# Two 64 KB hop operands, and what shares their space, change places in SBUF

## The chip, the cores and the metric

The kernel runs on one NeuronCore of a Trainium2 chip. The metric is the time of one execution on the device, in microseconds. The profile's engines are TensorE (PE, its weight loads PEld), VectorE (DVE), ScalarE (ACT), GpSimd (POOL) and SyncE (SP). A line such as L974 is a line of the kernel before.

## What is computed

Two layers of a graph network over 8 batches of 2048 nodes with 128 features, with one 2048 x 2048 adjacency matrix:

```python
# layer 0: h = relu(layernorm(x)), then two hops over A, and one projection of all of them
x1 = einsum('bnf,nw->bwf', h, A)
x2 = 2.0 * einsum('bnf,nw->bwf', x1, A) - h
x = x + relu(concat(h, x1, x2, x1, x2) @ Theta1 + bias)
# layer 1: h = relu(layernorm(x)), attention where A > 0
h = einsum('bnf,fo->bno', relu(layernorm(x)), w)
e = leaky_relu(h @ a_src [:, :, None] + h @ a_dst [:, None, :], 0.2)
x = x + einsum('bij,bjo->bio', softmax(where(A > 0, e, -inf)), h)
```

## The kernel before

**Layer 0** moves the projection ahead of the hops, so that what the hops multiply with A is 128 features wide. It works on two halves of four batches (`half`); a row of a hop operand is 4 x 128 = 512 float32 wide. `z` holds the operand of hop 1 for the whole half and `u` that of hop 2; each is `[128, 2, 16, 512]`, 64 KB in every partition: 16 tiles of 512 columns as a high part (`z_hi`, `u_hi`, the first 32 KB) and as a low part (`z_lo`, `u_lo`). The adjacency comes in chunks `a_raw` of 4 x 128 columns, which ScalarE rounds to `a_hi` (L460) and VectorE completes to `a_lo` (L637). For each of 16 output tiles `w` of a hop, `chunk` (L974 to L976) issues for each of 16 row tiles three matmuls with 512 moving columns: `a_hi` with the high part, `a_hi` with the low part, `a_lo` with the high part. Hop 1 moves `z`, hop 2 moves `u`:

```python
hi, lo = (u_hi, u_lo) if hop else (z_hi, z_lo)
```

That makes 16 x 16 x 3 = 768 matmuls per hop and half: 1536 that move `z` and 1536 that move `u`. The weights (the stationary operand) are the same two tiles in both. The results of hop 1 are written to `u` (L654, L656). In hop 1 of the first half, transposes of the mask (L1040) stand between the chunks; in hop 2, the projections and transposes of the tile before (L934, L945, L953) do.

**Layer 1** takes the eight batches one after another. Each batch has 16 weight tiles of 2048 columns (`wt`, four slots), made by VectorE at L741 from `s_b` (in `z_st` or `a_raw`), `rq` and the transposed mask `mt`. TensorE multiplies them with `g` at L989: `g0` for even batches, `g1` for odd ones. A float32 matmul of layer 1 has two records in the trace, 4096 in all. `x1_t` holds two batches of the residual, which SyncE loads from DRAM, VectorE adds to, and GpSimd stores (SyncE for the last batch, in three parts, L377).

**Space.** SBUF tensors are placed in the order in which they are declared, at multiples of 32 bytes. `mt` is a view of `z`, whose contents layer 1 no longer needs. `u` is declared in a `with` that closes at once, so that `wt`, `x1_t`, `g1` and `scaled` take its space; together they are 32768 + 16384 + 8320 + 8192 = 65664 bytes, 128 more than `u`. The order of the instructions on each engine, and the waits, are written out by hand and don't depend on the places.

Of the kernel before, what the change touches and what calls it, by code (L numbers as in the profile page):

```python
# [24 lines left out]
F32R = mybir.dt.float32r  # L25
BF16 = mybir.dt.bfloat16
# [6 lines left out]
P = 128  # L33
B, N, D = 8, 2048, 128
HB = B // 2
W = HB * D
NT = N // P
# [4 lines left out]
NW = 4  # L42
# [4 lines left out]
GE = D + 2  # L47
# [19 lines left out]
def layers(nc, wide, x, adj, theta, bias, gw, a_src, a_dst, z_dram, mt_dram, x1_dram, g_dram, ds_dram, pad_dram, out):  # L67
# [15 lines left out]
    with ctx:  # L83
        def sb(name, shape, dt=F32):
            return ctx.enter_context(nc.sbuf_tensor(name, shape, dt))

        def sem(name):
            return ctx.enter_context(nc.semaphore(name))


        z = sb("z", [P, 2, NT, W], F32R)
        z_hi, z_lo = z[:, 0], z[:, 1]
        a_raw = sb("a_raw", [P, Q, KQ * P])
        a_hi = sb("a_hi", [P, Q, KQ, P], F32R)
        a_lo = sb("a_lo", [P, Q, KQ, P], F32R)
# [32 lines left out]
        g0 = sb("g0", [P, NT, GE])  # L128
        s_b = [z_st[:, :, :, :].rearrange("p a e w -> p (a e w)"),
               a_raw[:, :, :].rearrange("p q c -> p (q c)")]  # L130
        mt = z[:, :, :, :].rearrange("p a t w -> p (a t w)").bitcast(BF16).rearrange("p (k n) -> p k n", k=NT)
        dm = sb("dm", [P, 2, 7])
        span = sb("span", [P, 2])
        rq = sb("rq", [P, 2, 2, NT])
        pad = sb("pad_zeros", [DMA, D])
        rden = sb("rden", [P, NT])
        with nc.sbuf_tensor("u", [P, 2, NT, W], F32R) as u:
            u_hi, u_lo = u[:, 0], u[:, 1]

        wt = sb("wt", [P, NW, N])  # L140
        x1_t = sb("x1_t", [P, 2, NT, D])
        g1 = sb("g1", [P, NT, GE])
        scaled = sb("scaled", [P, NT, D])
        x1 = [x1_t[:, e] for e in range(2)]
        g = [g0[:, :, :], g1[:, :, :]]

# [1110 lines left out]
def build(nc, x, adj, theta, bias, gw, a_src, a_dst, out):  # L1257

    pad_dram = nc.dram_tensor("pad", (2, DMA, D), F32).ap()
    z_dram = nc.dram_tensor("z_scratch", (2, 2, NT, P, W), F32).ap()  # L1260
    mt_dram = nc.dram_tensor("mask_scratch", (NT, P, N), BF16).ap()
    x1_dram = nc.dram_tensor("x1_scratch", (2, NT, P, W), F32).ap()
    g_dram = nc.dram_tensor("g_scratch", (2, NT, P, HB * GE), F32).ap()
    ds_dram = nc.dram_tensor("ds_scratch", (2, 2 * HB * NT, P), F32).ap()
    with nc.sbuf_tensor("wide", [P, 1], I32) as wide:
        layers(nc, wide, x, adj, theta, bias, gw, a_src, a_dst, z_dram, mt_dram, x1_dram, g_dram, ds_dram, pad_dram, out)
        layer1_wide(nc, wide, adj, x1_dram, g_dram, ds_dram, out)
# [16 lines left out]
```

How the kernel before makes its waits and increments, by code:

```python
def wait_alone(eng, sem, value, passed):  # L54
    eng.wait_ge(sem, value)
    eng.sem_inc(passed, 1)
# [2 lines left out]
def wait(eng, sem, value):  # L61
    if not isinstance(value, int) or value > 0:
        eng.wait_ge(sem, value)
# [214 lines left out]
            def load(half, k, e, seq):  # L279
                sp.wait_ge(batch_out, (half * HB + k) + 1)
                load_gs(half, k, e)
                sp.wait_ge(stored[e], seq * DMA + DMA)
                sp.dma_start(x1[e], x1_v[half, k]).then_inc(x1_in[e], DMA)
# [25 lines left out]
                def hop2(i, s):  # L312
                    w = i * 2 + s
                    if half == 0:
                        if isinstance(i, int) and i == 0:
                            sp.wait_ge(h_ready, NT + 2)
                        else:
                            wait_alone(sp, h_ready, i * 4 + (2 * s + NT - 1), passed)
                        sp.dma_start(xt[:, s], x_v[1, w]).then_inc(x_in[s], DMA)
                    if not is_last(w, 1):
                        chunks(tile_no(half, 1, w) + 1, w + 1)
                    elif half == 0:
                        chunks(tile_no(1, 0, 0), 0)
                    z_tile(half, 1, w, s)
                    if isinstance(i, int) and i == 0:
                        sp.wait_ge(h_ready, job_c(0, NT - 2 + s) + 3 if half else NT + 2)
                        wait(sp, x1_out[s], half * (NT // 2 * DMA))
                    else:
                        wait_alone(sp, h_ready, i * 2 + (3 * NT + s + 1) if half else i * 4 + (NT + 2 * s), passed)
```

## Time and profile before

| | |
|---|---|
| median of 3 runs | 1380.06 us (1378.0, 1380.06, 1380.24) |
| profiled execution: span from the first to the last instruction | 1377.2 us |
| PE busy | 1341.3 us, 97% |
| PEld busy | 1191.4 us, 87% |
| DVE busy | 809.5 us, 59% |
| ACT busy | 436.1 us, 32% |
| POOL busy | 120.8 us, 9% |
| mean granted TensorE clock | 0.995 |

The profiled execution has a span of its own; the time of that execution beside the span is not listed, so the median is set against it: 1380.06 - 1377.2 = 2.9 us lie around the span. Busy time is a union of an engine's instructions; a matmul's record overlaps the next one's, so that the pace of a stream is read from the distance of two starts, not from a duration.

### The profile page before, as it was taken

Reading aid. Unit: us, or ns where it says so; the run is one execution under the profiler, and the core shown is the slowest. Engines: PE = TensorE matmul, PEld = TensorE weight load, DVE = VectorE, ACT = ScalarE, POOL = GpSimd, SP = SyncE. Lnnn points to the kernel's source line nnn. Section 1 sums busy time; section 2 is a strip of 40 time slices with the busy share of each in tenths; the row PEclk is TensorE's granted clock in tenths of the full one; section 3 lists DMA queues with packets and bytes.
Section 4 is the critical chain, followed back from the end, with each engine's and each line's share of the span. In section 5 each row is a group of like instructions: output and inputs, shape, how many; then the busy total and the mean of one; then the engine's idle time right before and its main releaser. Section 6 shows DMA issues by size and latency. Waiting matters only on the chain. (4 is left out here: it accounts for less than half of the span.)

```text
span 1377.2 us, 25618 instructions
## 1 busy us (share of the span) xinstructions
PE 1341.3 (97%) x8709; PEld 1191.4 (87%) x8709; DVE 809.5 (59%) x1585; ACT 436.1 (32%) x935; POOL 120.8 (9%) x220
## 2 busy tenths in 40 slices
PE   5899999999999999999989999999999999999997
PEld 5887777788888888888868888899999999999997
DVE  4844444455556554343344455478777877777774
ACT  5843333345555553222233433310120101201011
POOL 1221111101111110000000000010000000000000
PEclk9999999999999999999999999999999999999999
DMA  5564554555556544344546766640303303033001
GB/s 150 185 202 150 154 155 149 161 175 185 178 188 194 179 163 153 122 122 121 177 128 203 222 215 199 209 164 1 123 23 101 112 11 123 10 112 99 24 32 31
DMA packets 233370, 185.99 MB, mean 135 GB/s; under 512 B 10416, under 2 KB 210000, under 8 KB 232304
## 3 DMA queue, kind: packets, MB, share of 16 engines
q1 hardware_dynamic: 217984, 135.88, 33.0%
q0 software_dynamic: 15344, 49.57, 9.6%
q8 instruction: 23, 0.38, 0.1%
q14 instruction: 19, 0.16, 0.0%
HBM read 134.81 MB, written 50.61 MB: 135 GB/s over the span
## 5 line engine op out<-in xcount | busy, mean ns | idle before, releaser
L989 PE MATMUL ps<-g,wt 128*128 128x129 f32 (+1 forms) x4096 | 462.0, 276 | 0.0
L989 PEld LDWEIGHTS ps<-g,wt 128*128 128x128 f32 x4096 | 460.2, 192 | 1.7 <-DVE wt L741 0.2
L637 DVE TENSOR_TENSOR a_lo<-a_raw,a_hi 128x512 fp32r<-128x512 f32 x256 | 176.3, 690 | 277.2 <-ACT a_hi L460 276.4
L460 ACT ACTIVATE a_hi<-a_raw 128x512 fp32r<-128x512 f32 x256 | 160.6, 630 | 427.6 <-PE ps L976 416.4
L974 PE MATMUL ps<-u,a_hi 128*128 128x512 f32 x512 | 209.8, 410 | 6.0 <-DVE a_lo L637 5.2
L974 PE MATMUL ps<-z,a_hi 128*128 128x512 f32 x512 | 205.1, 401 | 0.0
L976 PE MATMUL ps<-u,a_lo 128*128 128x512 f32 x512 | 202.9, 396 | 0.0
L975 PE MATMUL ps<-u,a_hi 128*128 128x512 f32 x512 | 202.4, 395 | 0.0
L975 PE MATMUL ps<-z,a_hi 128*128 128x512 f32 x512 | 199.6, 390 | 0.0
L976 PE MATMUL ps<-z,a_lo 128*128 128x512 f32 x512 | 199.4, 390 | 0.0
L741 DVE SCALAR_TENSOR_TENSOR wt<-a_raw,rq,z 128x2048 f32<-128x2048 f32 x64 | 149.4, 2350 | 41.3 <-PE ps L989 41.3
L741 DVE SCALAR_TENSOR_TENSOR wt<-z_st,rq,z 128x2048 f32<-128x2048 f32 x64 | 149.2, 2349 | 35.3 <-PE ps L989 34.6
L481 ACT ACTIVATE h<-xt,nmr,rstd 128x128 f32<-128x128 f32 x256 | 105.5, 483 | 45.8 <-DVE nmr L676 45.8
L974 PEld LDWEIGHTS ps<-u,a_hi 128*128 128x128 f32 x512 | 96.8, 189 | 26.1 <-issue 5.6
L976 PEld LDWEIGHTS ps<-u,a_lo 128*128 128x128 f32 x512 | 96.5, 189 | 23.8
L975 PEld LDWEIGHTS ps<-u,a_hi 128*128 128x128 f32 x512 | 96.8, 189 | 20.1
L976 PEld LDWEIGHTS ps<-z,a_lo 128*128 128x128 f32 x512 | 96.1, 188 | 20.3
L975 PEld LDWEIGHTS ps<-z,a_hi 128*128 128x128 f32 x512 | 96.4, 188 | 17.8
L974 PEld LDWEIGHTS ps<-z,a_hi 128*128 128x128 f32 x512 | 96.3, 188 | 17.6
L616 ACT ACTIVATE scaled<-ps,rden 128x128 f32<-128x128 f32 x128 | 33.9, 415 | 202.0 <-DVE rden L763 202.0
L945 PE MATMUL ps<-t_cat,ht 128*128 128x128 f32 x768 | 95.6, 283 | 1.4 <-ACT ht L489 0.9
L945 PEld LDWEIGHTS ps<-t_cat,ht 128*128 128x128 f32 x768 | 93.1, 199 | 4.5 <-ACT ht L489 2.3
(81 smaller groups left out, 838.7 us busy)
## 6 DMA issues: line engine op xcount, KB each, us to landing
a_raw<-in_adj SPq DMA_DIRECT2D x256, 256.0 KB, 2.7
xt<-in_x SPq DMA_DIRECT2D x64, 256.0 KB, 4.1
z_scratch<-z_st POOLq DMA_DIRECT2D x64, 256.0 KB, 2.6
zin<-z_scratch SPq DMA_DIRECT2D x64, 256.0 KB, 2.8
g_scratch<-g_st POOLq DMA_DIRECT2D x32, 260.0 KB, 2.4
g<-g_scratch SPq DMA_DIRECT2D x8, 1040.0 KB, 6.9
mask_scratch<-mask_t POOLq DMA_DIRECT2D x64, 128.0 KB, 2.3
x_scratch<-xt POOLq DMA_DIRECT2D x32, 256.0 KB, 4.4
```

Source lines behind the costliest of these rows:

```text
L460: nc.scalar.activation(a_hi[:, q].rearrange("p k c -> p (k c)"), a_raw[:, q, :], ACT.Copy).then_inc(hi_ready, 1)
L481: done = nc.scalar.activation(h[:, s, D * b:D * (b + 1)], xt[:, slot, b, :], ACT.Relu, bias=nmr[:, st, b:b + 1], scale=rstd[:, st, b:b + 1])
L616: last = nc.scalar.activation(scaled[:, t, :], ps[:, k, col:col + D], ACT.Copy, scale=rden[:, t:t + 1])
L637: nc.vector.tensor_tensor(a_lo[:, q].rearrange("p k c -> p (k c)"), a_raw[:, q, :], a_hi[:, q].rearrange("p k c -> p (k c)").bitcast(F32), ...
L741: nc.vector.scalar_tensor_tensor(wt[:, u, :], s_b[e], rq[:, e, 0, bass.ds(jj * NW + u, 1)], mt[:, jj * NW + u, :], ALU.max, ALU.mult).then ...
L945: last = nc.tensor.matmul(ps[:, bank, D * b:D * (b + 1)], h_t, t_cat[:, m, :], start=True, stop=True)
L974: nc.tensor.matmul(acc[s], a_hi[:, q, kk, :], hi[:, k, :], start=k == 0, stop=False)
L975: nc.tensor.matmul(acc[s], a_hi[:, q, kk, :], lo[:, k, :], start=False, stop=False)
L976: last = nc.tensor.matmul(acc[s], a_lo[:, q, kk, :], hi[:, k, :], start=False, stop=k == NT - 1)
L989: last = nc.tensor.matmul(ps[:, t // PER, col:col + GC], wt[:, u, P * t:P * (t + 1)], g[e][:, jj * NW + u, 0:GC], start=opens, stop=True, ...
```

## The change

`z` and `mt` are declared last, and `u` with its four successors first. Nothing else is edited; the instructions of every engine stand in the same order with the same waits before and after.

```diff
-        z = sb("z", [P, 2, NT, W], F32R)
-        z_hi, z_lo = z[:, 0], z[:, 1]
+        with nc.sbuf_tensor("u", [P, 2, NT, W], F32R) as u:
+            u_hi, u_lo = u[:, 0], u[:, 1]
+
+        wt = sb("wt", [P, NW, N])
+        x1_t = sb("x1_t", [P, 2, NT, D])
+        g1 = sb("g1", [P, NT, GE])
+        scaled = sb("scaled", [P, NT, D])
         a_raw = sb("a_raw", [P, Q, KQ * P])
...
-        mt = z[:, :, :, :].rearrange("p a t w -> p (a t w)").bitcast(BF16).rearrange("p (k n) -> p k n", k=NT)
         dm = sb("dm", [P, 2, 7])
...
-        with nc.sbuf_tensor("u", [P, 2, NT, W], F32R) as u:
-            u_hi, u_lo = u[:, 0], u[:, 1]
-
-        wt = sb("wt", [P, NW, N])
-        x1_t = sb("x1_t", [P, 2, NT, D])
-        g1 = sb("g1", [P, NT, GE])
-        scaled = sb("scaled", [P, NT, D])
+        z = sb("z", [P, 2, NT, W], F32R)
+        z_hi, z_lo = z[:, 0], z[:, 1]
+        mt = z[:, :, :, :].rearrange("p a t w -> p (a t w)").bitcast(BF16).rearrange("p (k n) -> p k n", k=NT)
```

The places, as the two built programs assign them (byte within the partition, and what is left of it by 256 and by 64):

```text
tensor            before  mod 256  mod 64     after  mod 256  mod 64
z, mt              16544      160      32    162176      128       0
u, wt             162048        0       0     16544      160      32
x1_t              194816        0       0     49312      160      32
g1                211200        0       0     65696      160      32
scaled            219520      128       0     74016       32      32
a_raw              82080      160      32     82208       32      32
a_hi               90272      160      32     90400       32      32
a_lo               98464      160      32     98592       32      32
ht                118944      160      32    119072       32      32
z_st              131232      160      32    131360       32      32
t_cat             149440      192       0    149568       64       0
w_ext             151488      192       0    151616       64       0
g0                152800      224      32    152928       96      32
```

Everything declared between the two blocks moves up by 128 bytes.

## Rows read from the trace of the kernel before

**Rows 1.** The page: span, busy time, and PE with its clock in 40 slices.

```profile
span 1377.2 us, 25618 instructions
...
PE 1341.3 (97%) x8709; PEld 1191.4 (87%) x8709; DVE 809.5 (59%) x1585; ACT 436.1 (32%) x935; POOL 120.8 (9%) x220
...
PE   5899999999999999999989999999999999999997
```

**Rows 2.** The windows: hop 1, hop 2, hop 1, hop 2, layer 1.

```profile
76.50:271.50 195.00, 194.04 (x1026) 151.17 (x1024) 89.75 (x171) 71.56 (x128) 35.53 (x66) 1.00 0.52 160
272.70:518.00 245.30, 245.30 (x1362) 209.57 (x1363) 139.96 (x494) 125.72 (x278) 32.37 (x60) 1.00 0.56 180
522.70:699.50 176.80, 176.11 (x785) 145.79 (x784) 71.66 (x121) 43.05 (x70) 2.68 (x5) 1.00 0.46 141
699.50:905.00 205.50, 200.30 (x944) 163.88 (x943) 106.47 (x312) 78.17 (x157) 16.22 (x30) 0.98 0.61 193
905.70:1370.00 464.30, 463.52 (x4110) 461.54 (x4109) 347.62 (x266) 58.69 (x160) 15.94 (x21) 1.00 0.21 68
```

**Rows 3.** PE's waits: releaser, us in total, times, longest.

```profile
PE ps L934 <- ACT h L481: 17.7, 2, 14.3
PE ps L974 <- DVE a_lo L637: 5.2, 1, 5.2
```

**Rows 4.** The tiles z and u: matmul durations, ns min/median/max.

```profile
L975 PE MATMUL ps<-z,a_hi x512: 387/389/397, 76.8 to 698.9; 128*128 128x512 f32 x171
...
L975 PE MATMUL ps<-u,a_hi x512: 392/394/628, 273.0 to 904.2; 128*128 128x512 f32 x171
```

**Rows 5.** Timeline of PE in hop 1, second half; 42 matmuls from first to last.

```profile
600.08 0.39 PE L974 MATMUL ps<-z,a_hi 128*128 128x512 f32 x1
600.30 0.39 PE L975 MATMUL ps<-z,a_hi 128*128 128x512 f32 x1
600.53 0.39 PE L976 MATMUL ps<-z,a_lo 128*128 128x512 f32 x1
...
609.60 0.39 PE L974 MATMUL ps<-z,a_hi 128*128 128x512 f32 x1
```

**Rows 6.** Timeline of PE in hop 2, second half; 30 matmuls from first to last.

```profile
831.10 0.40 PE L974 MATMUL ps<-u,a_hi 128*128 128x512 f32 x1
831.34 0.39 PE L975 MATMUL ps<-u,a_hi 128*128 128x512 f32 x1
831.57 0.39 PE L976 MATMUL ps<-u,a_lo 128*128 128x512 f32 x1
...
838.10 0.40 PE L974 MATMUL ps<-u,a_hi 128*128 128x512 f32 x1
```

**Rows 7.** Timeline of PE in hop 2 while the granted clock is 0.5.

```profile
716.92 0.63 PE L976 MATMUL ps<-u,a_lo 128*128 128x512 f32 x1
717.34 0.63 PE L974 MATMUL ps<-u,a_hi 128*128 128x512 f32 x1
...
718.62 0.63 PE L974 MATMUL ps<-u,a_hi 128*128 128x512 f32 x1
```

**Rows 8.** Windows of tile g: L989 in an even, an odd batch (PE, PEld, DVE, ACT).

```profile
1030.00:1075.00 45.00, 45.00 (x405) 45.00 (x404) 2.55 (x3) 0.87 (x3) 1.00 0.31 94
1090.00:1135.00 45.00, 45.00 (x406) 45.00 (x405) 2.55 (x3) 0.87 (x3) 1.00 0.25 83
```

**Rows 9.** Timeline of PE, other float32 matmuls, merged.

```profile
439.79 0.83 PE L953 MATMUL ps<-w_ext,ht 128*128 128x130 f32 x6
...
443.70 2.50 PE L945 MATMUL ps<-t_cat,ht 128*128 128x128 f32 x21
```

**Rows 10.** Groups by line and shape: mean ns, and what ended idle time.

```profile
L989 PEld LDWEIGHTS ps<-g,wt 128*128 128x128 f32 x4096 | 460.2, 192 | 1.7 <-DVE wt L741 0.2 <-issue 0.2 <-DVE total L647 0.2
...
L741 DVE SCALAR_TENSOR_TENSOR wt<-a_raw,rq,z 128x2048 f32<-128x2048 f32 x64 | 149.4, 2350 | 41.3 <-PE ps L989 41.3
L741 DVE SCALAR_TENSOR_TENSOR wt<-z_st,rq,z 128x2048 f32<-128x2048 f32 x64 | 149.2, 2349 | 35.3 <-PE ps L989 34.6 <-issue 0.7
...
L953 PE MATMUL ps<-w_ext,ht 128*128 128x130 f32 x256 | 34.0, 276 | 1.4 <-ACT ht L489 1.4
```

**Rows 11.** DMA issues of batches 6 (g0), 7 (g1), then the end.

```profile
g<-g_scratch SPq DMA_DIRECT2D x1, 1040.0 KB, 7.3
out<-x_t POOLq DMA_DIRECT2D x1, 1024.0 KB, 11.0
...
g<-g_scratch SPq DMA_DIRECT2D x1, 1040.0 KB, 5.8
...
out<-x_t SPq DMA_DIRECT2D x1, 256.0 KB, 2.4
```

## Prediction

> **What bounds the kernel now.** I read the page first, then the windows by stage, then PE's waits, and then the timeline of the longest matmul streams. PE is busy for 1341.3 of 1377.2 us, and its row of the 40 slices is 9 from the third slice to the last but one [rows 1]. By stage it is busy for 194.0 of 195.0, 245.3 of 245.3, 176.1 of 176.8, 200.3 of 205.5 and 463.5 of 464.3 us [rows 2]. Its longest waits are two of 17.7 us together (14.3 of them before its first instruction) and one of 5.2 us at the start of the second half's hop 2 [rows 3]. So TensorE sets the end everywhere between the first 40 us and the last 7 us, and the change can only move the time through the pace of TensorE's streams, or at the two edges.
>
> The instructions and their order are the same, so that nothing is added, removed or moved on any engine. What is left is whether the place of a tile changes how long an instruction on it takes. Therefore I compare streams of the same shape on tiles in different places.
>
> **Hops: the one place where the trace shows a difference.** In hop 1 the starts of L974 at 600.08 and 609.60 lie 42 matmuls apart [rows 5]: 9.52 / 42 = 226.7 ns each. In hop 2 those at 831.10 and 838.10 lie 30 apart [rows 6]: 7.00 / 30 = 233.3 ns each. The durations say the same, 389 against 394 ns at the median of 512 [rows 4]. The two streams have the same three matmuls, the same weights, the same 512 columns and the same clock. They differ in the moving tile: z at 16544 or u at 162048. Where the clock is granted at 0.5, three matmuls on u take 718.62 - 717.34 = 1.28 us, 427 ns each [rows 7], which is 512 columns at 1.2 GHz with nothing over. At the full clock 512 columns are 213 ns, so z costs 13 ns over that and u costs 20. A cost that is there at 2.4 GHz and gone at 1.2 looks like the feeding of the array, and not like work inside it. That makes the place of the moving tile the natural cause, but this trace can't separate the place from the hop.
>
> I take it that the 6.7 ns belong to the place. The change puts u where z was, to the byte, and z 128 bytes above where u was:
> - hop 2, 1536 matmuls on u: -1536 x 6.67 = -10.2 us. The dozen or so at the half clock gain nothing, which is 0.1 us; matmuls next to another stream may gain less.
> - hop 1, 1536 matmuls on z: +1536 x 6.67 = +10.2 us.
>
> The sum is 0. The bounds come from the same rows: each of the two terms can be 0 or 10.2, so the hops together can give anything from -10.2 to +10.2 us. I take the middle since place is the only thing in which the streams differ besides the hop, and both explanations give 0. By the distance of its weights, too, z would stand after the change exactly as u stood before it (162176 - 90400 = 162048 - 90272 = 71776). ScalarE and VectorE follow TensorE in both hops (DVE is busy 71.7 of 176.8 us in hop 1 and 106.5 of 205.5 in hop 2 [rows 2]), so a hop that runs 5 us faster or slower per half creates no new wait: of the 10.9 us that an output tile of hop 1 takes (48 x 226.7 ns), DVE needs 71.7 / 16 = 4.5.
>
> **Layer 1.** Its weights come from wt, which moves from 162048 to 16544, and every odd batch moves g1, which goes from 211200 to 65696. The odd batch already shows what a moving tile high up costs here: 406 records in 45.00 us on g1 against 405 on g0 [rows 8], 111 ns either way. Nor do the columns matter: 21 records of 128 columns lie in 2.50 us and 6 of 130 in 0.83 [rows 9]; less the last record's 0.27 us (276 ns in [rows 10]), 2.23 / 20 = 111 ns and 0.56 / 5 = 112 ns. Both of these streams take their weights from ht at 118944, a multiple of 32 but not of 64, where wt is a multiple of 256. So neither the height nor the alignment of either operand shows in this kind of matmul, and PEld is as busy as PE (461.5 of 463.5 us [rows 2]), with 192 ns for a load [rows 10]: the weight load sets the pace. I take 0. The bounds: the same 6.67 ns on each of 4096 records would be 27.3 us, with no row for it, since none here loads weights from below 82 KB.
>
> **VectorE, ScalarE and the DMAs.** L741 takes 2350 ns with a_raw and 2349 with z_st [rows 10], 49 KB apart; it waits for PE before nearly every group, 76.6 us of idle in all that the same rows give to L989 and issue, so even 100 ns more on each of 128 instructions (12.8 us) would lie in that cover. It would need 76.6 / 128 = 0.6 us more each to reach PE. x1_t and g1 lose a start at a multiple of 256 bytes. g0 has none today and g1 has one; their loads land after 7.3 and 5.8 us [rows 11], in stretches with other traffic. Were the 1.5 us due to the start, it would be 1.5 in a batch of 58 us. A store of 1 MB lands after 11.0 us, also in 58. Only the last part, of 256 KB and 2.4 us, stands on the end: I take +0.2 us, bounds 0 and 2.4 x (7.3 / 5.8 - 1) = +0.6.
>
> The Trainium skill has a rule on this ("DMA: Bandwidth & Descriptors", section "How a descriptor splits into AXI transactions"): a transaction starts at a multiple of 256 B, and bytes fetched below the descriptor's start still cost beats. As an estimate from that page, a 512 B piece that starts at 160 would be 21 beats instead of 16, and the last 2.4 us would grow by up to 0.7. The two g loads point the same way, 7.3 against 5.8 us, but not by themselves.
>
> **The edges.** The 14.3 us before the first instruction of PE are the loads of x and the first normalisation, in tiles that move by 128 bytes. I take 0, within 0.5 us either way. The wait of 5.2 us and the fall of the clock after it sit behind a chain of GpSimd and VectorE on small tiles and stay.
>
> **Sum.** 1377.2 + 0 (hops) + 0 (layer 1) + 0.2 (end) = 1377.4 of span; with the 2.9 us around it, 1380.3.
>
> **The rivals.**
> - **The place does nothing.** The 6.7 ns belong to hop 2 itself. For it: z and u stand in different stages, and no tile is moved from both places. Against it: no instruction of chunk differs. The time is the same, 1380.3; the durations tell it apart, as they would stay at 389 for z and 394 for u. "SBUF — State Buffer" of the Trainium skill (section "Who interferes with whom") speaks for this rival: PE has two read ports of its own, and PE and ACT never wait on anyone. By that rule neither hop moves. Against the rule, the trace has one stream of two that is 6.7 ns slower at an even pace, with no other engine tied to it.
> - **Both hops fast.** What is slow is the exact start of u, a multiple of 256, and not the height. After the change no hop operand starts there (160 and 128). Hop 2 gains 10.2 us and hop 1 loses nothing: 1380.1 - 10.2 = 1369.8. For it: z's start, 160, is equal by 256 to that of its weights, u's was not. Against it: z then starts at a multiple of 64 as u did. It decides if z stays at 227 ns.
> - **Both hops slow** (the other side). What makes z fast is that z and its weights a_hi and a_lo start at the same byte within 256 (160 and 160). After the change u stands at 160 and its weights at 32. If any offset between the two costs the 6.7 ns, u keeps its 233 ns and z takes them on: 1380.1 + 10.2 = 1390.3. For it: the pairs 160/160 fast and 0/160 slow are all that the trace has. Against it: 128 apart is the same by 64 and by 128, as before. It decides if the starts of L974 in hop 2 stay 0.70 us apart.
> - **Layer 1's weight loads slow down** from their new place: up to 1380.1 + 27.3 = 1407.
>
> **How the numbers follow.** Swap of the costs 0.50, place without effect 0.18, both fast 0.12, both slow 0.11, layer 1 slower 0.03, something unseen (head, DMA, clock) 0.06, a third of it each way and a third within 2.8 us. A measurement of this kernel tells a change from none at about 0.2%, 2.8 us. Of the first two cases I give 0.62 to within that, 0.03 to each side: neither term of the swap is known to better than a fifth, and the runs spread over 2.2 us. So same 0.62 + 0.02 = 0.64, faster 0.03 + 0.12 + 0.02 = 0.17, slower 0.03 + 0.11 + 0.03 + 0.02 = 0.19. The likeliest case alone has 1377.5 to 1383. To hold 8 in 10 the range must reach one of the two other cases; it goes down to that of both hops fast: 1369 to 1384.
>
> **What would show it.** In the trace after: the distance of L974's starts in hop 2 of the second half, 0.68 us for three matmuls; in hop 1, 0.70; the medians 389 for u and 394 for z; hop 1 of the second half near 182 us instead of 176.8, hop 2 near 200.5 instead of 205.5; L989 at 405 records in 45 us; L741 at 2350 ns. The prediction is wrong if hop 1 and hop 2 don't change by opposite amounts, or if the 111 ns of layer 1 move.

## The result, and the profile after

The changed kernel is slower: 1389.22 us median (1387.93 to 1389.73, 4 runs) against 1379.68 (1378.0 to 1380.24, 4 runs), a ratio of 1.0071 with a 95% interval from 1.0057 to 1.0085. Forecast were 1380.3 us, in a range of 1369 to 1384. The profiled execution took 1389.12 us; its span is 1387.4, 1.7 us less. The forecast added 2.9 us around the span, because it set the median against the span of another execution.

The page of the changed kernel, with the lines that answer to [rows 1]:

```profile
span 1387.4 us, 25618 instructions
...
PE 1349.3 (97%) x8709; PEld 1191.7 (86%) x8709; DVE 810.4 (58%) x1585; ACT 436.5 (31%) x935; POOL 120.6 (9%) x220
...
PE   4899999999999999999989999999999999999997
```

The span is 10.2 us longer and PE is busy for 8.0 us more. The same five stages by windows (hop 1, hop 2, hop 1, hop 2, layer 1; PE, PEld, DVE, ACT, POOL busy, clock, DMA), which answer to [rows 2]:

```profile
77.90:276.40 198.50, 198.03 (x1026) 151.08 (x1024) 90.25 (x171) 71.65 (x128) 35.56 (x66) 1.00 0.50 157
277.60:522.40 244.80, 244.76 (x1362) 209.82 (x1363) 139.91 (x494) 125.78 (x278) 32.38 (x60) 1.00 0.56 180
527.10:708.90 181.80, 181.11 (x785) 145.75 (x784) 72.66 (x121) 42.98 (x70) 2.69 (x5) 1.00 0.45 138
708.90:914.60 205.70, 199.98 (x945) 164.62 (x944) 106.44 (x312) 78.31 (x157) 16.23 (x30) 0.98 0.60 193
915.30:1379.70 464.40, 463.50 (x4110) 461.52 (x4109) 347.34 (x266) 58.60 (x159) 15.95 (x21) 1.00 0.22 68
```

Hop 1 of the first half takes 198.5 us for 195.0 before, hop 1 of the second half 181.8 for 176.8: together 8.5 us more, with the same number of instructions. Hop 2 takes 244.8 for 245.3 and 205.7 for 205.5: nothing came back. Layer 1 is at 464.4 for 464.3. The rest of the 10.2 us is 1.4 at the head (hop 1 starts at 77.9 instead of 76.5) and 0.5 behind layer 1, 0.4 of it in the last store. PE's longest waits, as in [rows 3]:

```profile
PE ps L934 <- ACT h L481: 18.6, 2, 15.7
PE ps L974 <- DVE a_lo L637: 5.7, 1, 5.7
```

The wait of 5.2 us is now 5.7, and the first one 1.4 us longer (15.7 for 14.3). The profiled executions of the experiments below begin hop 1 anywhere from 75.2 us (e4) to 78.3 (e6), so I take this for how the head varies; no run shows whether the places have a part in it. The matmul rows of z and of u (durations, ns min/median/max), as in [rows 4]:

```profile
L975 PE MATMUL ps<-z,a_hi x512: 392/394/400, 78.2 to 708.3; 128*128 128x512 f32 x171
```

```profile
L975 PE MATMUL ps<-u,a_hi x512: 387/393/628, 278.0 to 913.8; 128*128 128x512 f32 x171
```

z went from 389 to 394, as the forecast had it; u went from 394 only to 393 and not to 389. The timeline of PE in hop 1 of the second half, 27 matmuls from first to last, answers to [rows 5]:

```profile
600.32 0.39 PE L974 MATMUL ps<-z,a_hi 128*128 128x512 f32 x1
600.55 0.40 PE L975 MATMUL ps<-z,a_hi 128*128 128x512 f32 x1
600.79 0.39 PE L976 MATMUL ps<-z,a_lo 128*128 128x512 f32 x1
...
606.62 0.39 PE L974 MATMUL ps<-z,a_hi 128*128 128x512 f32 x1
```

(606.62 - 600.32) / 9 = 0.700 us for three matmuls, where [rows 5] gave 0.680. In hop 2, 12 matmuls from first to last, as in [rows 6]:

```profile
831.92 0.39 PE L974 MATMUL ps<-u,a_hi 128*128 128x512 f32 x1
...
832.61 0.40 PE L974 MATMUL ps<-u,a_hi 128*128 128x512 f32 x1
...
834.71 0.39 PE L974 MATMUL ps<-u,a_hi 128*128 128x512 f32 x1
```

(834.71 - 831.92) / 4 = 0.698 us, where [rows 6] gave 0.700. The starts are no longer evenly spaced (0.69 from the first to the second row), but the pace is the same within 1 ns per matmul.

### The profile page after: what moved, and what is told of

Same layout as the page of the kernel before. It is cut to its first block and busy times, and to the rows that moved or that the text cites. A ratio compares the mean times of both kernels' runs of the same rounds, so it can differ in the third digit from the quotient of the medians.

```text
span 1387.4 us, 25618 instructions
## 1 busy us (share of the span) xinstructions
PE 1349.3 (97%) x8709; PEld 1191.7 (86%) x8709; DVE 810.4 (58%) x1585; ACT 436.5 (31%) x935; POOL 120.6 (9%) x220
## 5 line engine op out<-in xcount | busy, mean ns | idle before, releaser
L989 PE MATMUL ps<-g,wt 128*128 128x129 f32 (+1 forms) x4096 | 462.0, 276 | 0.2 <-DVE wt L741 0.2
L989 PEld LDWEIGHTS ps<-g,wt 128*128 128x128 f32 x4096 | 460.2, 192 | 1.9 <-DVE wt L741 0.4
L974 PE MATMUL ps<-u,a_hi 128*128 128x512 f32 x512 | 209.3, 409 | 6.5 <-DVE a_lo L637 5.7
L974 PE MATMUL ps<-z,a_hi 128*128 128x512 f32 x512 | 207.0, 404 | 0.0
L975 PE MATMUL ps<-z,a_hi 128*128 128x512 f32 x512 | 202.9, 396 | 0.0
L976 PE MATMUL ps<-u,a_lo 128*128 128x512 f32 x512 | 202.8, 396 | 0.0
L975 PE MATMUL ps<-u,a_hi 128*128 128x512 f32 x512 | 202.6, 396 | 0.0
L976 PE MATMUL ps<-z,a_lo 128*128 128x512 f32 x512 | 202.4, 395 | 0.0
L741 DVE SCALAR_TENSOR_TENSOR wt<-a_raw,rq,z 128x2048 f32<-128x2048 f32 x64 | 149.3, 2349 | 41.4 <-PE ps L989 41.4
L741 DVE SCALAR_TENSOR_TENSOR wt<-z_st,rq,z 128x2048 f32<-128x2048 f32 x64 | 149.1, 2348 | 35.6 <-PE ps L989 34.9
L974 PEld LDWEIGHTS ps<-u,a_hi 128*128 128x128 f32 x512 | 97.1, 190 | 26.4 <-issue 6.1
L976 PEld LDWEIGHTS ps<-u,a_lo 128*128 128x128 f32 x512 | 96.8, 189 | 22.9
L976 PEld LDWEIGHTS ps<-z,a_lo 128*128 128x128 f32 x512 | 96.1, 188 | 22.6
L974 PEld LDWEIGHTS ps<-z,a_hi 128*128 128x128 f32 x512 | 96.3, 188 | 21.2
L975 PEld LDWEIGHTS ps<-u,a_hi 128*128 128x128 f32 x512 | 97.1, 190 | 19.5
L975 PEld LDWEIGHTS ps<-z,a_hi 128*128 128x128 f32 x512 | 96.4, 188 | 20.3
```

The lines of the kernel that those rows point to most:

```text
L741: nc.vector.scalar_tensor_tensor(wt[:, u, :], s_b[e], rq[:, e, 0, bass.ds(jj * NW + u, 1)], mt[:, jj * NW + u, :], ALU.max, ALU.mult).then ...
L974: nc.tensor.matmul(acc[s], a_hi[:, q, kk, :], hi[:, k, :], start=k == 0, stop=False)
L975: nc.tensor.matmul(acc[s], a_hi[:, q, kk, :], lo[:, k, :], start=False, stop=False)
L976: last = nc.tensor.matmul(acc[s], a_lo[:, q, kk, :], hi[:, k, :], start=False, stop=k == NT - 1)
L989: last = nc.tensor.matmul(ps[:, t // PER, col:col + GC], wt[:, u, P * t:P * (t + 1)], g[e][:, jj * NW + u, 0:GC], start=opens, stop=True, ...
```

## The experiments

The forecast named this outcome as a rival: what made z fast would be that it starts at the same byte within 256 as its weights a_hi and a_lo. All experiments place unused space between declarations; the instructions and their order stay the same. "Offset" is the start of the moving tile less that of a_hi, by 256 bytes.

**e1: u in step, nothing else moved.**

```diff
         rden = sb("rden", [P, NT])
+        sb("pad_last", [P, 104])
         with nc.sbuf_tensor("u", [P, 2, NT, W], F32R) as u:
```

> The kernel before with 416 bytes of unused space ahead of u, so that u (and wt, x1_t, g1, scaled with it) starts at 162464: the same byte within 512 as its weights a_hi and a_lo. z and the weights stay. Theory A (the offset between the moving tile and its weights, by 512 bytes, sets the pace; 0 is fast): hop 2 goes to 0.68 us for three matmuls, the kernel gains 1536 x 6.67 = 10.2 us, to about 1369.5, ratio 0.993. Theory B (hop 2 is slow by itself at any place, hop 1 was fast only low in SBUF): 0.70 us, no change, 1379.7. Theory C (the height of the tile sets the pace): no change either, since u stays high.

Measured: 1373.08 us against 1380.03, ratio 0.9952 (0.9936 to 0.9969). The first of three matmuls (L975 here) in hop 2 of the second half, on the timeline, 30 matmuls apart:

```profile
825.45 0.39 PE L975 MATMUL ps<-u,a_hi 128*128 128x512 f32 x1
...
832.25 0.39 PE L975 MATMUL ps<-u,a_hi 128*128 128x512 f32 x1
```

(832.25 - 825.45) / 10 = 0.680 us. u is as fast as z at the same height at which it was slow, so hop 2 is not slow by itself, nor is a place high in SBUF. That excludes Theories B and C. The gain is 7 us and not 10.2. From the first to the last start on u, the two hops 2 took 241.5 and 201.1 us, for 244.9 and 205.1 before: 3.4 and 4.0 less, where 5.1 each were expected. Many of the matmuls just behind a projection or transpose come unevenly in e1 too (225 to 236 ns apart), and those further on at 227.

**e2: the change, with both in step.**

```diff
         scaled = sb("scaled", [P, NT, D])
+        sb("pad_first", [P, 96])
         a_raw = sb("a_raw", [P, Q, KQ * P])
...
         rden = sb("rden", [P, NT])
+        sb("pad_last", [P, 104])
         z = sb("z", [P, 2, NT, W], F32R)
```

> The changed kernel (u low, z high) with 384 bytes of unused space ahead of a_raw and 416 ahead of z, so that both z and u start at the same byte within 512 as the weights. Theory A: both hops at 0.68 us for three matmuls, about 1369.5, ratio 0.993 to before, and 0.986 to the changed kernel. Theory B: hop 2 stays at 0.70 and hop 1, now high, too: 1389, ratio 1.007. Theory C: hop 1 at 0.70 and hop 2 at 0.68, 1379.7, ratio 1.000.

Measured: 1372.55 against 1380.03, ratio 0.9951 (0.9932 to 0.997). Its rows of the second matmul on z and on u:

```profile
L977 PE MATMUL ps<-z,a_hi x512: 389/389/397, 77.5 to 695.7; 128*128 128x512 f32 x171
```

```profile
L977 PE MATMUL ps<-u,a_hi x512: 387/389/628, 273.2 to 897.5; 128*128 128x512 f32 x171
```

Both are at 389 at the median, with u low and z high. The swap itself costs nothing: e1 and e2 have the operands in opposite places and agree within 0.6 us.

**e3: 128 bytes between z and its weights, no operand swapped.**

```diff
         z_hi, z_lo = z[:, 0], z[:, 1]
+        sb("pad_first", [P, 32])
         a_raw = sb("a_raw", [P, Q, KQ * P])
```

> The kernel before with 128 bytes of unused space between z and a_raw: every tile behind z moves by 128 bytes as in the change, but z and u keep their heights. z is then 128 bytes off its weights (384 by 512), u keeps its 96. Theory A: hop 1 slows to about 0.70 us for three matmuls, hop 2 stays; 1379.7 + 10 = 1389.5, ratio 1.007, which would be the whole loss of the change without moving a hop operand. Theories B and C (place or hop): no change, 1379.7, ratio 1.000.

Measured: 1387.91 against 1380.03, ratio 1.006 (1.0043 to 1.0077). This alone is nearly the whole loss of the change. z has not moved at all; its weights have. In hop 1 of the second half, 30 matmuls apart:

```profile
599.91 0.39 PE L975 MATMUL ps<-z,a_hi 128*128 128x512 f32 x1
...
606.88 0.40 PE L975 MATMUL ps<-z,a_hi 128*128 128x512 f32 x1
```

(606.88 - 599.91) / 10 = 0.697 us, the pace of u at the same offset of 128 in the changed kernel.

**e4: u 256 bytes past its weights.**

```diff
         rden = sb("rden", [P, NT])
+        sb("pad_last", [P, 40])
         with nc.sbuf_tensor("u", [P, 2, NT, W], F32R) as u:
```

> The kernel before with 160 bytes of unused space ahead of u: u is 256 bytes off its weights by 512. Theory A with a period of 256 bytes or less: hop 2 at 0.68 us for three matmuls, 1369.5, ratio 0.993. Theory A with a period of 512: 0.70 us or near it, 1379.7. Theories B and C: 0.70 us, 1379.7.

Measured: 1371.98 against 1380.03, ratio 0.9946 (0.993 to 0.9963); hop 2 at 0.680 us for three. The period is 256 bytes or less.

**e5: everything in step at a multiple of 256.**

```diff
+        sb("pad_zero", [P, 24])
         z = sb("z", [P, 2, NT, W], F32R)
...
+        sb("pad_last", [P, 104])
         with nc.sbuf_tensor("u", [P, 2, NT, W], F32R) as u:
```

> The kernel before with 96 bytes of unused space ahead of z and 416 ahead of u: z, a_hi, a_lo and u all start at a multiple of 256 bytes. In every fast stream so far both tiles started at 160 by 256. Theory A (only the offset of the moving tile to its weights counts, by 256 bytes): both hops at 0.68 us for three matmuls, 1372, ratio 0.995. Theory D (the start itself counts: 160 is fast for moving tile and weights, other starts are not): both hops at 0.70, 1390, ratio 1.007.

Measured: 1372.12 against 1379.41, ratio 0.9953 (0.9937 to 0.997), both hops at 0.680. It is the offset and not the start: 0 and 0 is as fast as 160 and 160. Theory D falls.

**e6, e7, e8: other offsets.** The diff is that of e6; in e7 the two numbers are 16 and 120, in e8 24 and 16.

```diff
         z_hi, z_lo = z[:, 0], z[:, 1]
+        sb("pad_first", [P, 8])
...
+        sb("pad_last", [P, 112])
         with nc.sbuf_tensor("u", [P, 2, NT, W], F32R) as u:
```

> The kernel before with 32 bytes of unused space behind z and 448 ahead of u: z is 224 bytes past its weights by 256 (32 short of them), u 32 past. Theory A1 (any offset other than 0 costs some 6 to 7 ns a matmul): both hops at 0.69 to 0.71 us for three. Theory A2 (the cost grows with the distance, 0 at 0 and 7 ns by 96): 32 bytes cost a third, 0.687. Theory A3 (offsets by 64 count in another way than those by 32, since one of them leaves 32-byte pieces out of step): different values for 32 here and 64 in the next kernel.

> The kernel before with 64 bytes behind z and 480 ahead of u: z is 192 bytes past its weights by 256, u 64 past. Theory A1: both hops at 0.69 to 0.71 us for three. Theory A2: 0.693. Theory A3: other values than at 32 and 224.

> The kernel before with 96 bytes behind z and 64 ahead of u: both are 160 bytes past their weights by 256 (96 short of them). Theory A1 and A2: 0.69 to 0.71 us for three in both hops, as 96 past gave 0.700. If z and u differ here at the same offset, the offset alone doesn't set the pace.

Measured, one run each: 1389.01, 1386.24 and 1391.34 us. The paces are in the table below: 32 bytes cost as much as 96, and no offset in steps of 32 but 0 runs at 0.680. That excludes Theory A2. In e8, z and u are alike at the same offset.

In e7, however, u shows two paces at its one offset of 64. In the first output tile of hop 2 of the second half, 24 matmuls apart:

```profile
706.13 0.39 PE L976 MATMUL ps<-u,a_hi 128*128 128x512 f32 x1
...
711.62 0.39 PE L976 MATMUL ps<-u,a_hi 128*128 128x512 f32 x1
```

That is 5.49 / 8 = 0.686 us. In the second output tile, 18 matmuls apart:

```profile
728.69 0.40 PE L976 MATMUL ps<-u,a_hi 128*128 128x512 f32 x1
...
732.89 0.40 PE L976 MATMUL ps<-u,a_hi 128*128 128x512 f32 x1
```

That is 4.20 / 6 = 0.700 us, with the clock granted in full in both. All through hop 2 of the first half the pace is near 0.688, and that hop takes 242.3 us for 244.9 before (first to last start on u); most of what e7 is faster than e6 lies there. So an offset other than 0 always costs time here, but the offset alone doesn't say how much. Theory A1 misses this stream, and Theory A3, by which 64 differs from 32, is not excluded. Why the pace changes at one offset is open.

**e9: a_lo out of step alone.**

```diff
         a_hi = sb("a_hi", [P, Q, KQ, P], F32R)
+        sb("pad_lo", [P, 32])
         a_lo = sb("a_lo", [P, Q, KQ, P], F32R)
...
+        sb("pad_last", [P, 72])
         with nc.sbuf_tensor("u", [P, 2, NT, W], F32R) as u:
```

> The kernel before with 128 bytes of unused space between a_hi and a_lo and 288 ahead of u: z and u start at the byte of a_hi by 256, and a_lo 128 bytes off it. Only one in three weight loads (that of a_lo for L976) is then out of step with the moving tile, and it runs while the matmul of L975 streams. Theory E (a load out of step disturbs the stream that runs beside it): starts of L975 and L976 lie further apart than 227 ns, the other two distances stay; three matmuls take 680 + 20 / 3 = 687 ns in both hops, the kernel 1375. Theory F (a matmul whose own weights came from another offset is slower itself): the distance from L976 to L974 grows instead, with the same sum. If the starting points of the tiles count and not the loads: 0.68 or 0.70.

Measured, one run: 1384.54, and 0.693 us for three in both hops, not 0.687. The three matmuls on z in a stretch of hop 1 of the second half (ns min/median/max; L976, L977 and L978 here are L974, L975 and L976 of the kernel before):

```profile
L976 PE MATMUL ps<-z,a_hi x217: 389/389/389, 539.7 to 689.4; 128*128 128x512 f32 x109
L977 PE MATMUL ps<-z,a_hi x217: 396/396/396, 539.9 to 689.6; 128*128 128x512 f32 x109
...
L978 PE MATMUL ps<-z,a_lo x217: 397/397/397, 540.1 to 689.9; 128*128 128x512 f32 x109
```

Which load runs beside which matmul is read from the timeline:

```profile
616.16 0.40 PE L977 MATMUL ps<-z,a_hi 128*128 128x512 f32 x1
616.16 0.19 PEld L978 LDWEIGHTS ps<-z,a_lo 128*128 128x128 f32 x1
616.39 0.40 PE L978 MATMUL ps<-z,a_lo 128*128 128x512 f32 x1
616.39 0.19 PEld L976 LDWEIGHTS ps<-z,a_hi 128*128 128x128 f32 x1
```

The first matmul has weights and load beside it in step and stays at 389. The second has a_hi as its weights while a_lo is loaded beside it: 396. The third has a_lo as its weights while a_hi is loaded: 397. Theories E and F each named one of the two, and each missed the other.

**e10: 16 bytes short and 8 bytes past.** The diff is against e1.

```diff
-        z = sb("z", [P, 2, NT, W], F32R)
+        z_space = sb("z", [P, 2 * NT * W + 8], F32R)
+        z = z_space[:, 4:4 + 2 * NT * W].rearrange("p (a t w) -> p a t w", a=2, t=NT)
...
-        with nc.sbuf_tensor("u", [P, 2, NT, W], F32R) as u:
+        with nc.sbuf_tensor("u", [P, 2 * NT * W + 8], F32R) as u_space:
+            u = u_space[:, 2:2 + 2 * NT * W].rearrange("p (a t w) -> p a t w", a=2, t=NT)
```

> The kernel e1 (both hops in step) with z moved within its space so that it starts 16 bytes short of its weights by 256, and u 8 bytes past them. Theory A1 (any offset but 0 costs the whole 6 to 7 ns): 0.70 us for three matmuls in both hops, 1390. Theory G (what counts is the same 32-byte or larger piece, a few bytes don't matter): 0.68, 1372.

Measured, one run: 1391.74; 0.710 us for three on z, the slowest of all, and 0.697 on u. A few bytes are enough; Theory G falls.

**e11: the change with only u in step.**

```diff
         scaled = sb("scaled", [P, NT, D])
+        sb("pad_first", [P, 96])
         a_raw = sb("a_raw", [P, Q, KQ * P])
```

> The changed kernel with 384 bytes of unused space ahead of a_raw and nothing else: u starts at the byte of its weights by 256, z stays 96 past them as u was before the change. Theory A (offset of the moving tile to its weights): hop 2 at 0.68 us for three matmuls, hop 1 at 0.70, the kernel at 1380, ratio 1.000: the swap of costs that was forecast, which the change itself missed by these bytes. If something else of the change costs time (the space of wt, x1_t, g1 or mt): above 1381.5.

Measured: 1381.78 against 1379.75, ratio 1.0014 (1.0004 to 1.0024). In hop 2 of the second half, 30 matmuls apart:

```profile
833.58 0.39 PE L975 MATMUL ps<-u,a_hi 128*128 128x512 f32 x1
...
840.38 0.39 PE L975 MATMUL ps<-u,a_hi 128*128 128x512 f32 x1
```

That is 6.80 / 10 = 0.680 us, and in hop 1, 6 apart:

```profile
600.58 0.40 PE L975 MATMUL ps<-z,a_hi 128*128 128x512 f32 x1
...
601.98 0.40 PE L975 MATMUL ps<-z,a_hi 128*128 128x512 f32 x1
```

1.40 / 2 = 0.700 us. This is the swap of the costs that was forecast. The time lies 2.0 us above the kernel before, and 0.3 above the 1381.5 that was set as the sign of a further cost. The trace accounts for about as much: hop 1 loses 8.6 and hop 2 gains 6.8 (the first to the last start on u took 241.4 and 201.8 us, for 244.9 and 205.1), and the last store, whose tile x1_t has moved, takes 0.4 more. The last is such a further cost, and small.

**e12: the mirror of e9, a_hi out of step.**

```diff
+        sb("pad_first", [P, 32])
         a_raw = sb("a_raw", [P, Q, KQ * P])
         a_hi = sb("a_hi", [P, Q, KQ, P], F32R)
+        sb("pad_lo", [P, 32])
...
+        sb("pad_last", [P, 40])
         with nc.sbuf_tensor("u", [P, 2, NT, W], F32R) as u:
```

> The mirror of e9: z and u start at the byte of a_lo by 256, and a_hi is 128 bytes off. In e9 the distance after L974 (own weights and the load beside it in step) was 227 ns, and those after L975 (load beside it out of step) and L976 (own weights out of step) were 233 and 234. If a matmul is slowed when its own weights or those loaded beside it are out of step, here each of the three has one such, and three take 0.70 us. If each of the two loads out of step costs the same 13 ns in sum, the same 0.70 or above. If only one kind (own or beside) counts, two of three are slow, 0.693 as in e9.

Measured, one run: 1388.22, 0.700 us for three. The same stretch as for e9 (L977, L978 and L979 are the three matmuls in order):

```profile
L979 PE MATMUL ps<-z,a_lo x215: 397/397/398, 539.6 to 689.4; 128*128 128x512 f32 x108
L977 PE MATMUL ps<-z,a_hi x215: 393/393/393, 539.9 to 689.7; 128*128 128x512 f32 x108
...
L978 PE MATMUL ps<-z,a_hi x215: 395/395/395, 540.1 to 689.9; 128*128 128x512 f32 x108
```

All three are slow (393, 395, 397), and each has its own weights or the load beside it out of step; the first, at 393, has both. The first reading that was put down for this run holds; so does the second, by which each load out of step costs about the same in sum, since both name 0.70; they are not told apart.

All streams together, second half, in steady stretches (e6 to e10 and e12 are one run each):

| offset by 256 | us for three matmuls | seen on |
|---|---|---|
| 0 | 0.680 | z before; z in e1, e4; u in e1, e4, e11; both in e2, e5 |
| 8 | 0.697 | u in e10 |
| 32 | 0.700 | u in e6 |
| 64 | 0.686 and 0.700 | u in e7 |
| 96 | 0.700 | u before, z after, u in e3, z in e11 |
| 128 | 0.697 to 0.698 | u after, z in e3 |
| 160 | 0.703 | z and u in e8 |
| 192 | 0.700 | z in e7 |
| 224 | 0.700 | z in e6 |
| 240 | 0.710 | z in e10 |
| 0 to a_hi, 128 to a_lo | 0.693 | z and u in e9 |
| 128 to a_hi, 0 to a_lo | 0.700 | z and u in e12 |

## Why the prediction was wrong

**What bounds the kernel** was right: PE is busy for 97% before and after, and the whole difference lies in its streams, the head and the end. Its row of the 40 slices is not 9 throughout, as the prediction reads it: the 21st slice is an 8, where the wait of 5.2 us lies.

**The term that failed is hop 2: -10.2 us, measured -0.3** (245.3 + 205.5 to 244.8 + 205.7). The step behind it said that u would take over z's pace since it takes z's place "to the byte". It did take the place; but in the pair of a moving tile and its weights the other one moved. Because wt, x1_t, g1 and scaled are 128 bytes longer than u, a_hi and a_lo went up by 128 bytes, and the offset of u came to 128 where z had had 0. e3 shows that these 128 bytes cost the 0.017 us for three without any swap, and e11 that with the offset at 0 hop 2 does run at 0.680.

**Hop 1: +10.2, measured +8.5.** The direction and the pace (0.700) were right. The size was off because the 6.67 ns were put on all 1536 matmuls. The first half's hop 1 lost 3.5 us and not 5.1. There, transposes stand between every 12 matmuls, and the first ones behind them come later than 227 ns also in the kernel before. A group of 12 took 2.82 us before and 2.89 after, 67 ns more and not 80: 64 x 67 ns = 4.3 us. Most of the rest is that the first and the third group were held up in the kernel before by 0.5 us more. The note that z would stand to its weights as u had stood (71776 bytes in both) was the right reason, and it should have been applied to u as well: its distance from the weights (73728 bytes for z before, 73856 for u after, 128 more) was not computed in the term, only named in a rival.

**The rivals.** "Both hops slow", with 1390.3 us and a chance of 0.11, is what happened: u keeps its pace and z takes on the slow one, because neither starts at the byte of its weights by 256; its test, the starts of L974 in hop 2 still 0.70 us apart, came out so. The range ended at 1384, so it left this case out. The objection I held against it (128 apart is the same by 64 and by 128) was only an assumption on the period, which e3, e4, e6, e7 and e8 show to be 256 bytes. "Both fast" would have needed the start at a multiple of 256 to be the slow one; e5 starts all tiles there and is fast. "The place does nothing" falls with e1: the same instructions in hop 2 go from 0.700 to 0.680 us with 416 bytes of unused space. For it spoke a rule of the Trainium skill ("SBUF — State Buffer", section "Who interferes with whom"): PE has two independent read ports of its own and never waits on anyone. The runs differ from the independence of the two: in e9 two of three matmuls take 7 and 8 ns more when, of the tiles that they and the loads beside them read, only a_lo has moved. One of the two reads a_hi and is slowed with a_lo loaded beside it.

**Layer 1** was right at 0. The rows of L989 in a stretch of an even and an odd batch, as in [rows 8], and of L741, as in [rows 10]:

```profile
1030.00:1075.00 45.00, 45.00 (x401) 44.82 (x400) 0.26 (x2) 0.87 (x3) 1.00 0.30 94
1095.00:1140.00 45.00, 45.00 (x406) 45.00 (x405) 2.55 (x3) 0.87 (x3) 1.00 0.30 94
```

```profile
L741 DVE SCALAR_TENSOR_TENSOR wt<-a_raw,rq,z 128x2048 f32<-128x2048 f32 x64 | 149.3, 2349 | 41.4 <-PE ps L989 41.4
L741 DVE SCALAR_TENSOR_TENSOR wt<-z_st,rq,z 128x2048 f32<-128x2048 f32 x64 | 149.1, 2348 | 35.6 <-PE ps L989 34.9 <-issue 0.7
```

The second stretch again has 406 records in 45 us. The first has 401, since a batch begins in it (PEld is idle for 0.2 us); the whole stage differs by 0.1 us. L741 stayed at 2349 and 2348 ns.

**The end: +0.2, measured +0.4.** The last store lands after 2.7 us in the changed kernel:

```profile
out<-x_t SPq DMA_DIRECT2D x1, 256.0 KB, 2.7
```

for 2.4 in [rows 11]. In e5, where x1_t starts at a multiple of 256 bytes again, it is back:

```profile
out<-x_t SPq DMA_DIRECT2D x1, 256.0 KB, 2.4
```

All other kernels here have 2.7; their x1_t starts at 32, 128, 160, 192 or 224 by 256. By the Trainium skill ("DMA: Bandwidth & Descriptors", section "How a descriptor splits into AXI transactions") a piece that doesn't start at a multiple of 256 bytes costs more beats. The trace agrees, with 0.36 us of the 0.7 that was estimated as the most.

**The chances.** I gave 0.68 to two cases whose sum is 0, because I counted the ways to explain the gap and not the ways to break the one condition under which a stream had been fast. The trace had a single fast pair (160 and 160) and a single slow one (0 and 160), and the change keeps the fast pair for neither hop: u stands at 160 with its weights at 32, and z at 128 with the same weights.

## What to carry to other kernels

Where each matmul loads its own weights and the stream is bound by TensorE, read the distance of the starts, compare it between stages of the same shape, and look at the places of both operands as a pair: here two tiles at the same byte by 256 gained 3% of every such matmul in a steady stretch, and a few bytes of unused space decided it. A change of declarations moves everything behind it, so list the starts of all tiles before and after, and compute every relation that could matter, not only those of the tiles that are named. The version with the least unused space here is the kernel before with 160 bytes ahead of u (e4, 1371.98 us, ratio 0.9946). e1, e2 and e5 lie within 1.1 us of it, and all four are faster than both kernels, by 0.5% and 1.2%.

## What the runs showed of the hardware

- A stream of 512-column float32r matmuls with a weight load each runs at 226.7 ns per matmul if the moving tile and the weights start at the same byte by 256, and slower at every other offset tried: at 232 to 237 ns at 8, 32, 96, 128, 160, 192, 224 and 240, and at 229 or 233 ns at 64, in different stretches of one run. Multiples of 512 and of 256 are alike, and the height in SBUF doesn't show (z at 16544 and at 162976, u at 16544 and at 162464).
- The loss is not tied to one load alone. With a_lo 128 bytes off, the matmul beside its load and the matmul that uses it take 396 and 397 ns for 389, the third 389. How the two reads disturb each other is open; the trace only shows which matmul pays.
- At the granted clock of 0.5, u before took 427 ns a matmul [rows 7] at an offset of 96, with nothing over its 512 columns. The offset doesn't show there: with u in step, in e5, six matmuls at that clock take 715.83 - 713.27 = 2.56 us, again 427 ns each.

```profile
713.27 0.63 PE L976 MATMUL ps<-u,a_hi 128*128 128x512 f32 x1
...
715.83 0.63 PE L976 MATMUL ps<-u,a_hi 128*128 128x512 f32 x1
```

- The float32 matmuls of layer 1, with 192 ns per load, stayed at 111 ns a record with wt at 0 and at 160 by 256, while the 16 tiles of g, 520 bytes apart, all start at different bytes by 256.
